# Two score tiles in each of the first four steps of a context-attention loop

**Profiler page.** How to read it: one execution, slowest core, us unless ns; L and a number is a source line. 1 busy time by engine, 2 the same in 40 slices (tenths; PEclk the granted TensorE clock), 3 DMA queues, 4 the chain that set the end, 5 groups by cost and what they waited for, 6 DMA issues and landing times.

```text
span 2742.6 us, 32353 instructions
## 1 busy us (share of the span) xinstructions
PE 2500.7 (91%) x12004; PEld 1864.5 (68%) x12004; DVE 1468.6 (54%) x2807; ACT 1339.7 (49%) x2218; POOL 279.2 (10%) x217
## 2 busy tenths in 40 slices
PE   3699999999956678887999999999999999999999
PEld 2355555655533455555888888888888888888887
DVE  5554555545378756655665555444444444444444
ACT  2355545545457454444555444444444444444444
POOL 4111010100023144420000000000000000000000
PEclk9699999999978789998999999999999999999999
DMA  2000000000010000002000000000000000000000
GB/s 89 0 1 1 1 1 1 1 1 1 1 32 1 18 3 2 2 1 63 11 12 13 12 12 12 12 12 12 12 12 12 12 12 12 16 13 1 9 24 31
DMA packets 48288, 33.94 MB, mean 12 GB/s; under 512 B 22736, under 2 KB 43652, under 8 KB 48004
## 3 DMA queue, kind: packets, MB, share of 16 engines
q1 hardware_dynamic: 48132, 31.87, 4.1%
HBM read 27.26 MB, written 4.19 MB: 11 GB/s over the span
## 4 chain that ended last, share of the span: by engine, by line
PE 53%; DMA 0%; DVE 0%; ACT 0%; SPq 0%; issue 0%; DVEq 0%
PE psum L2246 26%; PE psum L2259 18%; PE psum L2261 9%; PE psum L2223 0%; DMA rawe<-in_L_ffn_W_dram 0%; PE psum L1019 0%; SPq L1977 0%; DVE X L2094 0%; PE psum L2231 0%; DVE X L2100 0%; DVE WS L2019 0%; ACT L2185 0%; ACT WS L2153 0%; ACT hF L2185 0%; ACT hS_hi L2188 0%; SPq L1975 0%
## 5 line engine op out<-in xcount | busy, mean ns | idle before, releaser
L2259 PE MATMUL psum<-WS,hS_hi 128*128 128x512 f32 x2048 | 748.4, 399 | 0.2 <-DVE X L2100 0.2
L2185 ACT ACTIVATE hF<-psum,b 128x512 f32<-128x512 f32 x512 | 352.9, 689 | 724.5 <-PE psum L2246 724.4
L2070 DVE TENSOR_TENSOR hS_lo<-hF,hS_hi 128x512 fp32r<-128x512 f32 x512 | 348.5, 690 | 657.5 <-ACT hS_hi L2188 656.6
L2246 PE MATMUL psum<-zT_hi,WS 128*128 128x512 f32 x2048 | 643.4, 395 | 2.5 <-DVE zT_lo L2031 2.5
L2261 PE MATMUL psum<-WS,hS_lo 128*128 128x256 f32 x2048 | 573.0, 280 | 0.0
L2259 PEld LDWEIGHTS psum<-WS,hS_hi 128*128 128x128 f32 x2048 | 384.3, 188 | 100.0 <-DVE X L2100 10.5
L2261 PEld LDWEIGHTS psum<-WS,hS_lo 128*128 128x128 f32 x2048 | 386.1, 189 | 21.6
L2246 PEld LDWEIGHTS psum<-zT_hi,WS 128*128 128x128 f32 x2048 | 349.2, 188 | 70.1 <-issue 2.9
L2188 ACT ACTIVATE hS_hi<-psum,b 128x512 fp32r<-128x512 f32 x512 | 349.2, 682 | 0.0
L2246 PE MATMUL psum<-zT_lo,WS 128*128 128x512 f32 x1024 | 319.6, 393 | 0.0
L887 PE MATMUL psum<-PR,V 128*65 128x512 f32 (+1 forms) x576 | 298.6, 600 | 0.0
(11 more groups left out here) (325 smaller groups left out, 2986.0 us busy)
## 6 DMA issues: line engine op xcount, KB each, us to landing
rawe<-in_L_ffn_W_dram SPq DMA_DIRECT2D x64, 256.0 KB, 2.7
X<-in_x_dram SPq DMA_DIRECT2D x4, 1024.0 KB, 11.2
out_dram<-X SPq DMA_DIRECT2D x8, 512.0 KB, 2.9
QB<-RW SPq DMA_DIRECT2D x128, 0.5 KB, 1.7
b<-in_L_ffn_b_dram SPq DMA_DIRECT2D x1, 1024.0 KB, 6.9
H<-in_L_ffn_w_down_dram SPq DMA_DIRECT2D x1, 704.0 KB, 6.5
H<-in_L_ffn_w_gate_dram SPq DMA_DIRECT2D x1, 640.0 KB, 4.4
H<-in_L_ffn_w_up_dram SPq DMA_DIRECT2D x1, 640.0 KB, 5.5
```

Source lines behind the costliest of these rows:

```text
L2070: dve.tensor_tensor(hS["lo"][:, m % NH, :], hF[:, m % 2, :], f32(hS["hi"][:, m % NH, :]), ALU.subtract).then_inc(s["hs"], 1)
L2185: act.activation(hF[:, m % 2, :], bank[4 + m % 2][:], ACT.Gelu_apprx_tanh, bias=bias)
L2246: i = pe.matmul(bank[4 + m % 2][:], w1(x, e % 2, kk, f), zT[y][:, kk, c * CH:(c + 1) * CH], start=j == 0, stop=j == 5)
L2259: pe.matmul(bank[t].rearrange("p (x d) -> p x d", x=2), hS["hi"][:, m % NH, t * P:(t + 1) * P], w2_both(e % 2, f), start=f == 0, stop=False)
```

**Timings so far.**

| what | before |
|---|---|
| median of three runs | 2742.15 us (2738.84 to 2747.26) |
| the profiled execution, its time | 2744.29 us |
| its span | 2742.6 us |
| TensorE busy over the span | 2500.7 us, 91% |
| VectorE, ScalarE, GpSimd busy | 1468.6, 1339.7, 279.2 us |
| scores of the context attention, first and last matmul | 988.2 and 1220.4 us |
| TensorE busy in five stretches of 25 us, 1050 to 1175 us | 21.49, 21.00, 22.61, 22.33, 21.49 us |
| granted TensorE clock from 1025 to 1250 us | 1.00 |

**Reference program.**

```python
q = (query @ Wq + bq).reshape(B, Nq, H, D).transpose(0, 2, 1, 3)
k = (key_value @ Wk + bk).reshape(B, Nkv, H, D).transpose(0, 2, 1, 3)
v = (key_value @ Wv + bv).reshape(B, Nkv, H, D).transpose(0, 2, 1, 3)
attn = jnp.einsum('bhqd,bhkd->bhqk', q, k) * scale
attn = jnp.clip(attn, -CLAMP, CLAMP)
attn = jax.nn.softmax(attn, axis=-1)
attn = jnp.where(jnp.any(jnp.isnan(attn)), jnp.asarray(1.0 / Nkv, attn.dtype), attn)
x = jnp.einsum('bhqk,bhkd->bqhd', attn, v).reshape(B, Nq, Cq)
return x @ Wo + bo
...
x = x + _L1_xattn_ref(_layernorm(x, axis=-1), ctx_768, ...)
```

**Patch.** The scores of the next chunk are made in steps 0 to 3, two halves in each (one before the out projection's pieces and the weighing, one after), where they were made in steps 0 to 7, one in each. The clips follow them. The exponentials move from steps 3, 5, 7, 9 to steps 3, 4, 5, 6. The out projection's pieces move: normalising and turning from steps 1 and 5 to 1 and 6, turning back from 2 and 6 to 3 and 7, its splits on VectorE from 3 and 7 to 3 and 8, the projection and its addition from 4 and 8 to 5 and 9. The split of the queries for the chunk after next moves from step 8 to step 7. Two semaphores of the prologue become one.

```diff
 # VectorE
             for c in range(-1, NCH + 1):
                 for i in range(NI):
-                    if c + 1 < NCH and i < TC * NG:
-                        clip(c + 1, i)
+                    if c + 1 < NCH and i < TC:
+                        clip(c + 1, NG * i)
                     if c >= 1:
-                        t = 0 if i < 5 else 2
-                        if i in (1, 5):
+                        t = 0 if i < 6 else 2
+                        if i in (1, 6):
                             norm_out(c - 1, t)
                             norm_out(c - 1, t + 1)
-                        if i in (3, 7):
+                        if i in (3, 8):
                             split_out(c - 1, t)
                             split_out(c - 1, t + 1)
-                        if i in (4, 8):
+                        if i in (5, 9):
                             add_out(c - 1, t)
                             add_out(c - 1, t + 1)
-                    if i == 8 and c + 2 < NCH:
+                    if c + 1 < NCH and i < TC:
+                        clip(c + 1, NG * i + 1)
+                    if i == 7 and c + 2 < NCH:
                         split_q(c + 2)
 # ScalarE
                     if c >= 1:
                         if i == 0:
                             keep_outs(c - 1, 2)
-                        if i in (2, 6):
-                            t = 0 if i < 5 else 2
+                        if i in (3, 7):
+                            t = 0 if i < 6 else 2
                             split_out(c - 1, t)
                             split_out(c - 1, t + 1)
-                    if c + 1 < NCH and i in (3, 5, 7, 9):
-                        weights(c + 1, (i - 3) // 2)
-                    if i == 8 and c + 2 < NCH:
+                    if c + 1 < NCH and 3 <= i < 3 + TC:
+                        weights(c + 1, i - 3)
+                    if i == 7 and c + 2 < NCH:
                         split_q(c + 2)
 # TensorE
                     if 0 <= c < NCH:
                         turn_weights(c, i)
-                    if c + 1 < NCH and i < TC * NG:
-                        scores(c + 1, i)
+                    if c + 1 < NCH and i < TC:
+                        scores(c + 1, NG * i)
                     if c >= 1:
-                        t = 0 if i < 5 else 2
-                        if i in (1, 5):
+                        t = 0 if i < 6 else 2
+                        if i in (1, 6):
                             turn_out(c - 1, t)
                             turn_out(c - 1, t + 1)
-                        if i in (2, 6):
+                        if i in (3, 7):
                             turn_back(c - 1, t)
                             turn_back(c - 1, t + 1)
-                        if i in (4, 8):
+                        if i in (5, 9):
                             project_out(c - 1, t)
                             project_out(c - 1, t + 1)
                     if i == 0 and c >= 1:
                         weigh(c - 1, NI - 1)
                     if i and 0 <= c < NCH:
                         weigh(c, i - 1)
+                    if c + 1 < NCH and i < TC:
+                        scores(c + 1, NG * i + 1)
```

**Outcome.** The kernel needs nearly the same time, 0.44% more.

The changed kernel takes 2754.71 us (median of six runs, 2751.43 to 2756.88) against 2741.76 us of the kernel before in six runs: a ratio of 1.0044, with a 95% interval of 1.0034 to 1.0054. It is 13 us slower. The profiled execution took 2754.45 us.

What follows compares the result with a forecast made beforehand. TensorE was taken to bound the main loop. Waits of 12.7 + 13.7 us fall and 23 + 15 + 5 rise: about 16 us slower at most, 12 after slack, so 2754 us, range 2736 to 2774.

Steps and rivals of the forecast that it cites:

- The cost of the query split ahead of oS_lo: Main loop, step 7: the query split precedes VectorE's second oS_lo split; about 2.5 us waiting in six chunks, 15 us.
- GpSimd slowing VectorE: Query split on VectorE, up to 3.27 us long: 5 us more where GpSimd slows VectorE.
- The chain of score and clip: Steps 0 to 3: score tiles share one bank pair and wait for clips; 3.2 us a chunk, 23 us in seven.
- The waits that fall: TensorE's waits: 12.7 us for the exponential at a chunk's first transposes and 13.7 for oS_lo at the out projection go.
- slack that it did not name: Whole loop: slack elsewhere gives some back, so about 16 us slower at most becomes 12.

**Why the prediction was right.**

The time was right, 2754 us forecast and 2754.7 measured, and so was the direction. The cause of the net loss is the query split's new place in VectorE's order: with the query split back in step 8 and all the rest of the change kept, the kernel took 2743.6 us in place of 2754.7, where the kernel before takes 2741.8. With VectorE's part of it alone put back, it took 2745.5 us. The other parts of the change, large as they are, come out nearly even. The direction and this mechanism were foreseen; that the time is right to a microsecond is luck, as the sizes below show.

**The cost of the query split ahead of oS_lo.** The prediction said that the query split, now in step 7, stands ahead of VectorE's second oS_lo split (oS_lo is the low part of the output, which the projection needs beside the high part oS_hi that ScalarE writes) and holds up the second projection. The trace shows it: in one round oS_hi is ready at 1099.40, VectorE's next instruction is the query split, which waits for ScalarE's half of it until 1100.34 and ends at 1101.61, and the projection starts at 1101.99 after a wait of 1.53 us. Step 9 takes 5.58 to 6.19 us in the five rounds with a query split, in place of 3.80. The Trainium skill says the same of the queue, on its page PSUM — Partial Sum Buffer, section Engine vs sequencer instructions: the queues of ScalarE, VectorE and GpSimd are strictly first in, first out. The trace agrees, with VectorE idle while work that was ready stood second in line.

**Its size was twice too large.** The prediction put 15 us for six rounds at 2.5 us, and 5 us more for GpSimd slowing VectorE. Against the same kernel with the split in step 8, rounds 1 to 5 are 2.34, 1.78, 2.41, 1.79 and 1.82 us longer and round 6 is not: 10.1 us. The sixth round has no query split to pay for, and VectorE's split took 1.23 us in three of the five rounds and 1.80 and 1.83 in the others, not the up to 3.27 us that the prediction read in the kernel before. There it stood beside an operation of GpSimd in every round of the loop and took 2.1 to 3.3 us, as the timeline has it:

```profile
1093.72 2.34 POOL L1494 TENSOR_TENSOR X<-X,bo 128x1024 f32<-128x1024 f32 x1
```

GpSimd's addition ran from 1093.72 to 1096.06. VectorE's split began at 1093.88 and ended at 1097.15, about 1.1 us after the addition did, which is near its length alone. The Trainium skill's page SBUF — State Buffer, section Who interferes with whom, states that a VectorE instruction with two SBUF inputs contends with a GpSimd instruction that reads SBUF, and that this contention is an exclusive lock. The trace agrees, as far as GpSimd's times can be trusted: the two longer splits of the changed kernel also end 1.1 us after the addition beside them. In the changed kernel the scores, and with them GpSimd's subtractions, come earlier, and its addition overlaps the split in two rounds only, by some 0.7 us.

**The chain of score and clip.** The prediction put 23 us for it: with two tiles in a step, weighing alone and transposes alone don't fill the time from a tile's start to the end of its clip. A step with nothing else in it takes 4.42 us for 3.07 us of matmuls. Steps 0 to 3 take 17.25 us against 10.92 before; less the four extra score tiles of 0.93 us that is 2.6 us in each of six rounds and 7.2 in round 0, 22.9 us in all. The sum was right, its shares were not: 3.2 us had been forecast for each of the seven rounds. In round 0 there is no out projection to fill the gaps, and TensorE, idle for 7 us ahead of it in both kernels, was at half its clock for longer in the changed one; how the 7.2 us divide between these two was not measured. The windows of the kernel before, then after:

```profile
1005.00:1009.00 4.00, 2.01 (x9) 2.02 (x10) 1.75 (x1) 1.83 (x2) 3.92 (x3) 0.50 0.00 0
1009.00:1012.00 3.00, 2.84 (x13) 2.41 (x13) 0.92 (x1) 0.60 (x1) 2.67 (x4) 0.55 0.00 0
1012.00:1016.00 4.00, 4.00 (x23) 2.82 (x22) 3.18 (x3) 0.89 (x2) 3.52 (x2) 1.00 0.00 0
```

```profile
1006.00:1012.00 6.00, 4.40 (x16) 3.86 (x16) 2.00 (x3) 0.04 (x1) 5.19 (x3) 0.50 0.00 0
1012.00:1016.00 4.00, 3.84 (x11) 2.47 (x10) 2.73 (x3) 0.60 (x1) 2.07 (x1) 0.51 0.00 0
1016.00:1021.00 5.00, 4.10 (x24) 3.03 (x23) 3.18 (x3) 0.60 (x1) 1.76 (x2) 1.00 0.00 0
```

The granted clock (before the last two numbers) is back at full 1.00, the level of 2.4 GHz, by 1012 us before and by 1016 after, although that round began 2.7 us earlier.

**The waits that fall.** The prediction counted 12.7 us for the exponential and 13.7 for the projection's wait for oS_lo, 26.4 in all, the second because the out projection's first half comes a step later. By the waits listed, 12.6 us of the first went, and the second fell from 13.7 to 9.4 us, to 0.5 with the query split back. But the out projection need not move for that: with the scores, clips and exponentials moved alone, no wait for oS_lo is listed at all. In the kernel before it was again VectorE's order that made the wait, in step 7 of a round:

```profile
1054.28 0.66 ACT L1734 ACTIVATE oS_hi<-psum 128x256 fp32r<-128x256 f32 x2
...
1056.05 0.92 DVE L1605 TENSOR_SCALAR PS<-psum,lim 128x616 f32<-128x616 f32 x1 [1.66 <-PE psum L1833]
...
1057.00 1.44 DVE L1609 TENSOR_REDUCE m<-PS 128x16 f32<-128x1232 f32 x1
...
1058.36 0.74 DVE L1621 TENSOR_TENSOR oS_lo<-psum,oS_hi 128x256 fp32r<-128x256 f32 x2
...
1058.83 0.50 PE L1888 MATMUL psum<-Wo_hi,oS_hi 128*128 128x256 f32 x2 [1.52 <-DVE oS_lo L1621]
```

oS_hi is ready at 1054.94, but the clip and the row maximum stand ahead of oS_lo and end at 1058.44. The change takes the clips out of that step.

By the length of steps the falls are less than by the waits: without the query split, steps 4 to 9 take 15.11 us against 22.07 - 4 x 0.93 = 18.35 before (14.48 us with the out projection not moved), 3.2 us in each of six rounds, 19.4 us, and 1.6 us in rounds 0 and 7: 21 us.

So the prediction's -26 + 23 + 20, cut from 16 to 12 for slack that it did not name, is by measurement -21 + 22.9 + 10.1 = 12.0 us. The falls were taken 5 us too large and the query split 10 us too large, and the cut of some 4.6 us, for which no run shows a source, happens to make up the difference.

**The theory that fell on the way.** After the result the chain of score and clip looked like the main cause, since it has the longest list of waits (17.8 us). With the scores, clips and exponentials moved alone the kernel took 2742.3 us, the same as before: each full round is 1.3 us shorter, round 0 is 6.7 us longer. With the out projection and the query split moved alone it took 2756.9 us, as much as the whole change, but by another sum: there VectorE's query split ran beside GpSimd's work and took 2.46 to 2.74 us, the projection waited 3.08 to 3.20 us for oS_lo in each of five rounds, and TensorE's granted clock fell to 0.50 for some 3 to 6 us at the end of each of these waits or soon after. The one full round of that run without a query split took 30.49 us against 33.00 before. Six such rounds would save 15 us, an estimate from that one round; the out projection moved alone, with the query split kept behind oS_lo, was not run.

**What to carry to other kernels.**

An instruction that nobody waits for soon, put one place ahead of one that TensorE waits for, can cost its own wait and length in every round; on an engine that takes its instructions in program order, look at what stands directly ahead of the operand that the bottleneck needs, and put the work without a deadline behind it. A list of waits does not say which part of a change is to blame: waits that appear and waits that vanish can come from the same part and cancel, so do each part alone before choosing one. Read the duration of an instruction that is to be moved where it runs alone, as in the loop it may hold a neighbour's time: in the kernel before, the split that took 2.1 to 3.3 us in the loop took 1.23 us ahead of the loop.

**What the runs showed of the hardware that was not expected.**

A wait of TensorE costs more than the idle time that the profile lists. A step with the chain lists 0.58 + 0.32 = 0.90 us of idle time and is 1.35 us longer than its matmuls; the projection after the query split lists 1.53 us and its step is 1.78 us longer. The sum of the six waits that the change touches (clip, oS_lo, exponential, PT, qS_lo, OO) is 37.9 us before and 39.3 after, by the listings of TensorE's waits, while the loop grew by 12 us. A part of this can be read from the rows of one score tile in the kernel before:

```profile
1099.21 0.30 PE L1833 MATMUL psum<-KM_hi,qS_lo 128*128 128x308 f32 x1
...
1099.36 0.30 PE L1833 MATMUL psum<-KM_hi,qS_hi 128*128 128x308 f32 x1
```

The second matmul starts 0.15 us after the first, which is listed as busy for 0.30. So the last matmul ahead of a wait is listed some 0.15 us beyond the time at which the next could have started, and the wait that much too short: an estimate from these two rows, and twice that in a step with two waits. Lengths of steps are the better measure.

TensorE's clock can fall in the middle of the loop and stay low for several us. With the query split alone in step 7 the granted clock fell from 1.00 to between 0.50 and 0.59 in two places, each right behind a wait of 1.81 us for the exponential, where the kernel before kept 1.00 behind the same wait. That run was 5.5 us slower than before with nearly the same waits. With the out projection and the query split moved, it fell to 0.50 at the end of each of the five waits of 3.08 to 3.20 us for oS_lo, or soon after; in the changed kernel, whose waits for oS_lo are 2.1 us at most, it stayed at 1.00 in rounds 1 to 6.
